# Another order of the matmuls inside each attention step and each linear step of a two-layer hybrid kernel

## The edit

The three pieces of an attention step change places: transposes of u-2, output product of u-3, then the scores of u. In the steps `key`, `query`, `spread` and `expert` the narrow product for earlier indices goes first and the wide one for this index second. No piece, wait or buffer is added or removed, and the other engines keep their order. The diff, cut to its core (the `spread` and `expert` steps are turned round in the same way):

```diff
                 elif kind == "scores":
                     _, t, j, u = s
-                    if u < UNITS:
-                        g = u // 2
-                        ...
-                        bank = w_claim(pe, n, ("s", t, j, u))
-                        ...
-                        last.then_inc(w_fill(("s", t, j, u)), 1)
                     if 2 <= u < UNITS + 2:
                         bank = w_claim(pe, n, ("pt", t, j, u - 2))
                         pe.wait_ge(p_ready, nth(n, 32, 16 * t + 8 * j + u - 2))
                         ...
                     if u >= 3:
                         y = u - 3
                         ...
                         pe.wait_ge(pts_ready, nth(n, 32, 16 * t + 8 * j + y))
                         ...
+                    if u < UNITS:
+                        g = u // 2
+                        ...
+                        bank = w_claim(pe, n, ("s", t, j, u))
+                        ...
+                        last.then_inc(w_fill(("s", t, j, u)), 1)
 ...
                 elif kind == "key":
                     k = s[1]
+                    if k >= 3 and k % 2 == 1:
+                        kk = k - 3
+                        ...
+                        pe.wait_ge(k_ready, nth(n, KEYS, kk + 1))
+                        ...
                     if k < KEYS:
                         ...
                         mm(bank[0:TILE, :], xsb[:, g, c * TILE:(c + 1) * TILE], wsb[:, 0, :], start=False).then_inc(l_fill(("zk", k)), 1)
-                    if k >= 3 and k % 2 == 1:
-                        k -= 3
-                        ...
 ...
                 elif kind == "query":
                     _, j, u = s
-                    if u < BLOCKS:
-                        ...
                     if u > GROUPS and u % GROUPS == 1:
                         c = u // GROUPS - 1
                         ...
                         pe.wait_ge(q_ready, nth(n, 2 * BLOCKS, j * BLOCKS + u - 2))
                         ...
+                    if u < BLOCKS:
+                        ...
```

More of the change, by code:

```diff
@@ L688, in window @@
                     _, t, j, u = s
-                    if u < UNITS:
-                        g = u // 2
-                        if u == 0:
-                            pe.wait_ge(qs_ready, nth(n, 4, 2 * t + j))
-                            pe.wait_ge(kbd_ready, nth(n, 4, 2 * t + j))
-                        bank = w_claim(pe, n, ("s", t, j, u))
[L696 to L708, removed]
-                        last.then_inc(w_fill(("s", t, j, u)), 1)
                     if 2 <= u < UNITS + 2:
@@ L737, in window @@
                             last.then_inc(w_fill(name), 1)
+                    if u < UNITS:
+                        g = u // 2
+                        if u == 0:
+                            pe.wait_ge(qs_ready, nth(n, 4, 2 * t + j))
+                            pe.wait_ge(kbd_ready, nth(n, 4, 2 * t + j))
+                        bank = w_claim(pe, n, ("s", t, j, u))
+                        for pp in range(2):
+                            for m in range(2):
+                                wc = 4 * (u % 2) + 2 * pp + m
+                                dst = bank[64 * m:64 * m + WTOK, pp * HEADS * WTOK:(pp + 1) * HEADS * WTOK]
+                                low, right = g == GROUPS - 1 and j == 1, wc == WCOLS - 1
+                                cut = t == 1 and (low or right)
+                                last = mm(dst, qs[:, j, g, wc * WTOK:(wc + 1) * WTOK], kbd[:, j, wc, :, :], stop=not cut)
+                                if cut:
+                                    kindno = {(True, False): 0, (False, True): 1, (True, True): 2}[(low, right)]
+                                    last = mm(dst, C("maskq")[:, kindno * WTOK:(kindno + 1) * WTOK],
+                                              C("maskk")[:, kindno * HEADS * WTOK:(kindno + 1) * HEADS * WTOK],
+                                              start=False)
+                        last.then_inc(w_fill(("s", t, j, u)), 1)
                 elif kind == "heads":
@@ L799, in linear @@
                     k = s[1]
+                    if k >= 3 and k % 2 == 1:
+                        kk = k - 3
+                        bank = l_claim(pe, n, ("g",)) if kk == 0 else lbank[lplace[("g",)][0]]
+                        if kk == 0:
+                            pe.wait_ge(xs_ready, nth(n, 2, 1))
+                        pe.wait_ge(k_ready, nth(n, KEYS, kk + 1))
+                        for odd in range(2):
+                            g, c = (kk + odd) // TILES, (kk + odd) % TILES
+                            last = mm(bank[64 * odd:64 * odd + 64, :], xs[:, c * GROUPS + g, :, :].rearrange("p i d -> p (i d)"), kf[:, (kk + odd) % 4, :],
+                                      start=kk == 0, stop=kk == KEYS - 2)
+                        if kk == KEYS - 2:
+                            last.then_inc(l_fill(("g",)), 1)
                     if k < KEYS:
@@ L846, in linear @@
                             last.then_inc(l_fill(("d", j)), 1)
+                    if u < BLOCKS:
+                        c, g = u // GROUPS, u % GROUPS
+                        tokens, features = slice(j * HALF, (j + 1) * HALF), slice(c * 128, (c + 1) * 128)
+                        bank = l_claim(pe, n, ("zq", j, u))
+                        mm(bank[:, 0:HALF], wsa[:, 1, features], xsa[:, g, tokens], stop=False)
+                        mm(bank[:, 0:HALF], wsb[:, 1, features], xsb[:, g, tokens], start=False).then_inc(l_fill(("zq", j, u)), 1)
                 elif kind == "denom":
@@ L853, in linear @@
                     _, j, u = s
[L854 to L861, removed]
                     if u > GROUPS and u % GROUPS == 1:
@@ L870, in linear @@
                                 last.then_inc(l_fill(("y", j, g // 2)), 1)
+                    if u < BLOCKS:
+                        if u == 0:
+                            pe.wait_ge(rsplit_ready, nth(n, 2, j))
+                        bank = l_claim(pe, n, ("bc", j, u))
+                        select = headsel[:, u * 128:(u + 1) * 128]
+                        mm(bank[:, 0:HALF], select, ra, stop=False)
+                        mm(bank[:, 0:HALF], select, rb, start=False).then_inc(l_fill(("bc", j, u)), 1)
                 elif kind == "mix":
@@ L893, in linear @@
                     tokens = slice(j * HALF, (j + 1) * HALF)
[L894 to L902, removed]
                     if e >= GROUPS + 1 and (e - GROUPS - 1) % GROUPS == 0:
@@ L912, in linear @@
                             last.then_inc(l_fill(("acc", j)), 1)
+                    if e == 0:
+                        pe.wait_ge(gt_ready, nth(n, 2, 1))
+                        bank = l_claim(pe, n, ("acc", j))
+                        for part in range(PARTS):
+                            mm(bank[:, 0:HALF], ebias[:, part, :], gtb[:, tokens], start=part == 0, stop=False)
+                    if e < MIXES:
+                        bank = l_claim(pe, n, ("gb", j, e))
+                        mm(bank[:, 0:HALF], expsel[:, e * 128:(e + 1) * 128], gtb[:, tokens]).then_inc(l_fill(("gb", j, e)), 1)
                 elif kind == "store":
```

## What the kernel has to compute

```python
# window attention, block t (t == 1: shifted, with a mask)
attn = einsum('bwhnd,bwhmd->bwhnm', q, k) * scale      # "scores"
attn = softmax(attn + mask, axis=-1)
out  = einsum('bwhnm,bwhmd->bwhnd', attn, v)           # "output product"
x = (out @ wp + bp) + x
x = gelu(layer_norm(x) @ w1 + b1) @ w2 + b2 + x
...
# linear attention
q, k = elu(x @ wq.T + wq_b) + 1, elu(x @ wk.T + wk_b) + 1
kv   = einsum('bshx,bshz->bhxz', k_cos, v) ...          # also with sin
qkv  = einsum('bshx,bhxz->bshz', q_cos, kv_cos) + ...   # divided by denom
t = t + concat @ dense_w.T + dense_b
...
# experts
gates = top-2 of softmax(x @ router_w + router_b), renormalised
t = t + sum over experts of gate * (x @ expert_w + expert_b)
```

## The kernel as it stood

| what | value |
|---|---|
| median of three runs | 7568.37 us |
| profiled execution, its own time | 7592.2 us |
| its span | 7590.4 us |
| TensorE (PE) busy | 6773.2 us, 89% |
| VectorE (DVE) busy | 4810.1 us, 63% |
| ScalarE (ACT) busy | 3708.9 us, 49% |
| GpSimd (POOL) busy | 414.3 us, 5% |
| mean granted TensorE clock | 0.967 |
| PE busy from 3060 to 3080 us | 20.00 of 20.00 us |
| PE busy from 3160 to 3180 us | 17.98 of 20.00 us |

### Its profile

How to read it: one execution, slowest core, us unless ns; L and a number is a source line. 1 busy time by engine, 2 the same in 40 slices (tenths; PEclk the granted TensorE clock), 3 DMA queues, 4 the chain that set the end, 5 groups by cost and what they waited for, 6 DMA issues and landing times.

```text
span 7590.4 us, 148302 instructions
## 1 busy us (share of the span) xinstructions
PE 6773.2 (89%) x53940; PEld 3681.9 (49%) x53940; DVE 4810.1 (63%) x9396; ACT 3708.9 (49%) x6721; POOL 414.3 (5%) x164
## 2 busy tenths in 40 slices
PE   7988899988999889998889988889988899888997
PEld 4444454444544445544445444445444454444442
DVE  4656666666566565666666666666666666666665
ACT  3544445544445444454444554444544445544453
POOL 0000000000000000000000000000000000000000
PEclk9999999999999999999999999999999999999998
DMA  1000000000000000000000000000000000000000
GB/s 42 13 16 21 21 14 13 15 21 21 14 16 12 21 21 14 16 12 21 21 21 12 10 21 21 21 14 16 12 21 21 20 10 12 21 21 21 12 16 20
DMA packets 93361, 133.68 MB, mean 18 GB/s; under 512 B 22080, under 2 KB 75456, under 8 KB 91968
## 3 DMA queue, kind: packets, MB, share of 16 engines
q1 hardware_dynamic: 92480, 122.30, 6.5%
HBM read 19.45 MB, written 12.85 MB: 4 GB/s over the span
## 4 chain that ended last, share of the span: by engine, by line
PE 72%; DVE 14%; issue 6%; ACT 4%; SPq 1%; DMA 1%; DVEq 0%; ACTq 0%
PE lbank L605 37%; PE wbank L605 28%; PE wbank L715 5%; DVE lrs L1203 2%; DVE mx L1161 1%; SPq L572 1%; PE wbank L743 1%; DMA xsb<-lxparts 1%; ACT qs L956 1%; DVE qf L1260 1%; ACT rs L949 1%; ACT lrs L993 1%; DVE qf L1250 1%; PE wbank L635 1%; DVE xh L1135 1%
## 5 line engine op out<-in xcount | busy, mean ns | idle before, releaser
L966 ACT ACTIVATE pts<-wbank 98x452 f32<-98x452 f32 x1024 | 556.8, 544 | 937.0 <-PE wbank L715 936.6
L605 PE MATMUL wbank<-kbd,qs 128*49 128x196 f32 x8192 | 933.3, 344 | 47.3 <-DVE pr L1163 47.3
L998 ACT ACTIVATE ex<-lbank,cst 112x512 f32<-112x512 f32 x896 | 586.6, 684 | 605.9 <-PE lbank L605 602.2
L1236 DVE SCALAR_TENSOR_TENSOR kf<-ex,lbank 112x512 f32<-112x512 f32 x896 | 591.7, 684 | 416.6 <-ACT ex L998 409.5
L1260 DVE TENSOR_TENSOR qf<-qf,lbank 128x392 f32<-128x392 f32 x1024 | 534.8, 558 | 444.6 <-PE lbank L605 435.4
L1161 DVE TENSOR_REDUCE mx<-wbank 113x8 f32<-113x392 f32 x1024 | 575.1, 562 | 312.3 <-PE wbank L605 285.6
L1047 POOL TENSOR_TENSOR kbd<-ks,cst 128x1568 f32<-128x1568 f32 x128 | 361.6, 2836 | 6905.6 <-DVE ks L1144 6905.6
L605 PEld LDWEIGHTS wbank<-kbd,qs 128*49 128x49 f32 x8192 | 488.4, 125 | 455.8 <-issue 261.6
L963 ACT ACTIVATE pr<-pr 113x392 f32<-113x392 f32 x1024 | 538.8, 526 | 343.9 <-DVE pr L1163 327.3
L1005 ACT ACTIVATE ex<-lbank,cst 128x392 f32<-128x392 f32 x1024 | 552.2, 586 | 296.0 <-PE lbank L605 296.0
L605 PE MATMUL wbank<-xh,wts 128*128 128x392 f32 x1536 | 567.3, 505 | 129.6 <-DVE xh L1135 102.7
(11 more groups left out here) (158 smaller groups left out, 9415.2 us busy)
## 6 DMA issues: line engine op xcount, KB each, us to landing
qf<-lxh SPq DMA_DIRECT2D x512, 98.0 KB, 2.2
xsa<-lxparts SPq DMA_DIRECT2D x512, 49.0 KB, 1.9
xin<-x_dram SPq DMA_DIRECT2D x32, 392.0 KB, 4.2
xsb<-lxparts SPq DMA_DIRECT2D x256, 49.0 KB, 1.9
out_dram<-yo SPq DMA_DIRECT2D x32, 392.0 KB, 3.2
qf<-weights_dram SPq DMA_DIRECT2D x1, 1600.0 KB, 10.8
qf<-consts_dram SPq DMA_DIRECT2D x1, 1536.0 KB, 14.0
cst<-consts_dram SPq DMA_DIRECT2D x1, 1434.0 KB, 10.7
```

The source lines that it names most:

```text
L605: return nc.tensor.matmul(dst, lhsT, rhs, start=start, stop=stop)
L966: nc.scalar.activation(pts[:, u % 2, :, :], bank[0:2 * WTOK, :].rearrange("p (k q) -> p k q", k=4)[:, :, 0:PAIRQ], ACT.Copy)\
L998: nc.scalar.activation(ex[0:TILE, s[1] % 3, :], bank[0:TILE, :], ACT.Exp, bias=C("minus1", TILE)).then_inc(e_ready, 1)
L1236: V.scalar_tensor_tensor(out=kf[:, k % 4, :], in0=ex[0:TILE, k % 3, :], scalar=1.0, in1=lbank[lplace[("zk", k)][0]][0:TILE, :], op0=ALU.mi ...
```

## A guess before measuring

TensorE was taken to bound the attention and key steps, busy 20.00 of 20.00 us. Waits of 146 us less 105 us of saved switches made 41 us, added to 7568: about 7610 us, range 7480 to 7710 us.

## Timing with the edit

Run time went up by 0.92%.

The kernel with the new order takes 7644.44 us (median of four runs) where the kernel before takes 7575.42 us beside it: a ratio of 1.0092, 95% interval 1.0071 to 1.0112, so about 69 us slower. The profiled executions are 7649.6 and 7590.4 us long.

What follows compares the result with a forecast made beforehand.

Steps and rivals of the forecast that it cites:

- switches of weight width are paid, and are saved: TensorE, attention and key steps: about ten plus four narrow islands vanish per image, saving 3.4 us per image, 105 us in all.
- narrow island: TensorE: narrow products such as key product and scores between wide pieces, costing about 0.24 us in switches of weight width.
- moved waits outweigh the savings: 31 merged images: narrow products put first wait 4.7 us per image, 146 us, against 105 us saved; 41 us slower.
- The key product's wait: Key steps: the product waits for exp and elu of a tile just made, 1.7 us; about 1.5 us lost per image.
- The query sums: Query steps: the narrow product hits the same kind of chain as the key product, about 1.4 us.
- The spread steps: Three wide products in a row after the narrow one, over two banks each freed by a 0.56 us multiply: about 1.4 us.
- the scores keep enough distance: Attention pieces: in the key stage one whole step of about 3.7 us still lies between scores and their transposes.
- The rival: Most waits fall into slack of VectorE and ScalarE, so saved switches win, at about 7490 us; chance of faster 0.38.

## Review

### Why the prediction was right in direction and wrong in size

**The main cause.** The kernel became about 69 us slower (ratio 1.0092, 1.0071 to 1.0112) because in the query, spread and expert steps the narrow product, which needs a tile that VectorE has just been given to make, was put ahead of the wide product that used to cover its wait and that keeps ScalarE and VectorE fed. With these three kinds of steps alone put back to wide first, everything else of the change kept, the kernel took 7560.23 us, a ratio of 0.9988 (0.9965 to 1.0011). Against the whole change that is 1.04%, about 79 us. The clock is not the cause: of the runs with a granted clock of 0.973, two with the whole change took 7637.67 and 7638.38 us, two with the three put back 7557.61 and 7559.09 us, and two of the kernel before 7555.96 and 7558.71 us. TensorE's waits on the tiles of these three kinds of steps account for most of it: 81.1 + 56.2 + 24.9 = 162.2 us with the whole change, 38.7 + 42.1 + 13.7 = 94.5 us with the three put back, 67.7 us less.

**That switches of weight width are paid, and are saved: right, but too many were counted.** The prediction took about 0.24 us for a narrow island between wide pieces. In the key stage two islands went, and a step fell from 4.05 to 3.52 us, 0.53 us where 2 x 0.24 was counted. TensorE's busy time fell by 119.5 us, where 105 us of savings were forecast; but 54 us of that are the clock. In the merged images without a long stretch at the lower clock it fell from 208.8 to 206.4 us, by 2.4 us where 3.4 us had been counted. The query, spread and expert steps save nothing: with them in the new order on top of the attention steps, TensorE is busy for 206.8 us per image, without them for 206.3 us. The Trainium skill (TensorEngine Tiling (Array Packing), section Key Properties) says that a change of the tiling mode drains the engine; this case's trace agrees in kind, and has the price: a key product of 64 columns takes 0.91 us up to scores of 49 columns and 1.01 us up to a wide product.

**That moved waits outweigh the savings: right, but counted over the merged images alone, and this is the step that failed.** The sum was taken over the 31 merged images, 146 us of waits less 105 us of savings. The two ends, the first image's attention and the last image's linear steps, were put at nothing; but they run with nothing merged, so that each wait there is paid in full. With the new order in these two ends alone, the kernel was slower by a ratio of 1.0055 (1.0025 to 1.0086), about 42 us, of which the forecast had none. The merged images lose more than forecast as well, about 2.25 us each (234.13 instead of 231.88 us, long images of the next paragraph left out) where 146 - 105 = 41 us makes 1.3 us each: in one image TensorE stands still for 27.7 instead of 23.1 us, close to the 4.7 us forecast, but the savings are smaller. That the sum of the waits fits is luck, since the key product's share was too high and two other waits were missing.

**What no step had: the clock.** In the profile before, 5 of 30 merged images are long: they ran for 27 us or more at a stretch at a granted clock of 0.50 and took 242.3 instead of 231.9 us. With the new order none did, which gave 5 x 10.4 = 52 us back. So it is luck, too, that the loss is not near 69 + 52 = 121 us, an estimate from these numbers. It is also why the kernel with the new order in the merged images alone had a ratio of only 1.0024 (0.9998 to 1.0049), about 18 us. Why the long images are gone stays open.

**The key product's wait, forecast at 1.5 us per merged image: wrong.** TensorE waited 24.9 us on the key tile in all, 13.7 us of that in the last image: (24.9 - 13.7) / 31 = 0.36 us per merged image. Attention pieces from the merge lie between in most steps. With attention and key steps alone in the new order the kernel is not slower than before.

**The query sums, forecast at 1.4 us per image: right.** The wait on the query tile rose from 38.9 to 81.1 us; less the 2.8 us that the last image adds (9.7 after, 6.9 before), 39.4 / 31 = 1.3 us. **The spread steps, 1.4 us: right in mechanism, too large in size.** A spread step takes 3.41 us instead of 2.91 us, 0.33 us of that as a recorded wait for one of the two banks. Over the whole kernel the wait on that multiply rose from 34.9 to 56.2 us, 0.7 us per merged image.

**That the scores keep enough distance: true in the key stage, false elsewhere.** Two waits were overlooked. ScalarE copies transposes only after the exp of the unit behind, which needs scores that now end a step later; and the output product's bank is freed on VectorE only after the maximum and subtraction of such late scores. These waits came to 94.5 and 64.4 us, where a wait of 47.3 us on the subtraction went. They are most plain in the first image, which takes 139.9 us to its first shifted projection instead of 122.6 us. So the attention order by itself gains nothing from its switches: in a merged image TensorE is busy for 2.5 us less and stands still for 2.4 us more. The kernel with this order alone is faster, by a ratio of 0.9964 (0.9937 to 0.9991), because none of its images has the long stretch at the lower clock.

**The rival, that the waits fall into slack and the time ends near 7490 us:** it does not hold. The attention order alone took 7553.43 us, but by the clock; its waits did not fall into slack. The linear steps alone in the new order took 7747.62 us, a ratio of 1.0221 (1.0151 to 1.0292).

The parts do not add up exactly: attention alone -27 us, keys on top +18 us, query, spread and expert on top of attention +97 us, which is 88 us where the whole change costs 69 us. Each of these has an interval of some 20 us and its own share of the clock, and the islands that join depend on both neighbours.

### What to carry to other kernels

Ordering pieces on an engine that runs its list in order has two prices, the switch between kinds of pieces and the cover that each piece gives the wait of the next; put first what other engines are waiting for, last what waits for them, and save switches only among pieces whose inputs are a full step old. Test the parts of such a reordering apart, and compare their runs at the same granted clock: here one part seemed a gain of 27 us and was none at an equal clock, while another lost 79 us. The kernel before by itself took from 7540.19 us at 0.975 to 7640.62 us at 0.960, more than the whole change costs. And price the first and the last pass of a software pipeline by themselves: 2 of 33 passes (one ahead of the 31 merged ones and one behind) made 42 of 69 us here.

### What the runs showed of the hardware that had not been expected

The order of the pieces changed how often TensorE stayed at the lower level of its clock in the middle of the work. Before, 5 of 30 merged images have a stretch of 27 us or more at a granted clock of 0.50, from 2029.57 to 2056.88 us in one of them. Each such stretch begins within some 2 us of the point where TensorE, after a wait, takes up the experts' gates:

```profile
2028.43 0.52 PE L605 MATMUL lbank<-identb,gparts 112*96 112x112 bf16 x7 [2.22 <-DVE gparts L1342]
```

The other 25 images have this wait as well and no such stretch. With the whole change no image has one, and in the traces of all the kernels it is the same: 16 of 90 merged images with the old attention order have one, none of 150 with the new one. What decides it is not shown.

In the last image's key stage, too, the granted clock differs. The two rows are views of windows of that stage, after and before (window; length; busy us of PE, PEld, DVE, ACT, POOL; granted clock; DMA share; GB/s).

```profile
7474.00:7525.00 51.00, 36.01 (x120) 10.62 (x124) 18.43 (x28) 18.85 (x29) 0.00 (x0) 0.83 0.08 18
```

```profile
7441.00:7473.00 32.00, 30.77 (x112) 9.54 (x112) 18.17 (x28) 18.16 (x29) 0.00 (x0) 0.91 0.12 29
```

It is 0.83 instead of 0.91. Both stages begin, after an idle wait of some 8 us, at the lower level, 1.2 GHz, at which a wide matmul takes 0.63 us. Before, the 0.38 us of the upper level come back about 6 us later, at 7446.97 us; after, with a wait in every pair, about 18 us later, at 7492.76 us, and until then a pair takes 7482.48 - 7477.97 = 4.51 us instead of 3.15 us. That the waits kept the clock down is not shown. Three other kernels have the same waits in this stage, and the 0.38 us come back after about 9 us with the attention and key steps in the new order, 14 us with the two ends, and 45 us with the linear steps alone. With these waits the return was later each time, but by amounts that no run here explains.

The Trainium skill (Perfetto Trace Analysis, section Optimization Strategy) holds that the same gap repeating on the engine that should be saturated can mean too few buffers. The 0.33 us gap of the spread steps agrees, with two banks for three wide products in a row; the 1.06 us gap of the last key stage does not, as it ends with the tile that the narrow product reads.
